# Time mixing of a two-layer block: three operations moved to ScalarE, new orders of work, preparation spread over the first turns, the experts' first fetch issued earlier

**Trace summary.** How to read it: one execution, slowest core, us unless ns; L and a number is a source line. 1 busy time by engine, 2 the same in 40 slices (tenths; PEclk the granted TensorE clock), 3 DMA queues, 4 the chain that set the end, 5 groups by cost and what they waited for, 6 DMA issues and landing times. The chain is left out here.

```text
span 1452.9 us, 34419 instructions
## 1 busy us (share of the span) xinstructions
PE 1224.0 (84%) x13103; PEld 1101.8 (76%) x13103; DVE 1019.6 (70%) x2722; ACT 615.0 (42%) x1713; POOL 751.8 (52%) x1038
## 2 busy tenths in 40 slices
PE   3888888888885688888888787269999999999995
PEld 2567777777774477777777776269999999999995
DVE  4279999999985578878778775436666766667664
ACT  1224444444431255445455453135454545545451
POOL 0144445444443344466566563635666566575652
PEclk9779999999997699999999998579999999999998
DMA  7400000000002100001111011123433434334332
GB/s 112 154 13 2 3 3 3 3 2 3 3 2 68 26 19 23 23 15 23 23 23 23 16 23 23 29 74 64 87 74 77 103 77 81 70 81 103 48 48 23
DMA packets 77617, 60.67 MB, mean 42 GB/s; under 512 B 37354, under 2 KB 71694, under 8 KB 77454
## 3 DMA queue, kind: packets, MB, share of 16 engines
q1 hardware_dynamic: 55118, 36.93, 10.0%
q0 software_dynamic: 19968, 21.14, 9.2%
q10 hardware_dynamic: 2368, 0.40, 0.2%
HBM read 38.44 MB, written 19.99 MB: 40 GB/s over the span
## 5 line engine op out<-in xcount | busy, mean ns | idle before, releaser
L2082 ACT ACTIVATE d_hid<-banks,expert_b 128x246 f32<-128x246 f32 x320 | 131.4, 463 | 217.2 <-PE banks L2113 212.5
L1951 POOL DMA_INDIRECT out<-d_res,d_who x80 | 129.7, 1621 | 153.3 <-DVE d_res L2039 128.2
L2011 DVE TENSOR_TENSOR d_hid_lower<-d_hid,d_hid_upper 128x492 fp32r<-128x492 f32 x160 | 102.8, 670 | 127.0 <-ACT d_hid_upper L2074 127.0
L2113 PE MATMUL banks<-d_xg_upper,d_w_upper 128*128 128x246 f32 x640 | 180.8, 282 | 8.7 <-DVE d_xg_lower L2002 5.2
L2131 PE MATMUL banks<-d_w_upper,d_hid_upper 128*123 128x256 f32 x640 | 183.2, 286 | 0.0
L2113 PE MATMUL banks<-d_xg_lower,d_w_upper 128*128 128x246 f32 x640 | 180.6, 282 | 0.0
L2131 PE MATMUL banks<-d_w_lower,d_hid_upper 128*123 128x256 f32 x640 | 180.2, 281 | 0.0
L2113 PE MATMUL banks<-d_xg_upper,d_w_lower 128*128 128x246 f32 x640 | 180.1, 281 | 0.0
L2131 PE MATMUL banks<-d_w_upper,d_hid_lower 128*123 128x256 f32 x640 | 179.6, 281 | 0.0
L582 POOL TENSOR_TENSOR a_kq<-a_kq,a_tot 128x128 f32<-128x128 f32 x192 | 86.5, 457 | 127.5 <-PE banks L974 115.3
L2113 PEld LDWEIGHTS banks<-d_xg_upper,d_w_upper 128*128 128x128 f32 x640 | 123.2, 192 | 10.5 <-issue 6.7
(11 more groups left out here) (286 smaller groups left out, 3272.4 us busy)
## 6 DMA issues: line engine op xcount, KB each, us to landing
expert_w<-in_L_ffn_W SPq DMA_DIRECT2D x16, 1024.0 KB, 5.4
x_stream<-in_L_attn_query SPq DMA_DIRECT2D x64, 64.0 KB, 2.3
out<-b_x SPq DMA_DIRECT2D x64, 64.0 KB, 4.7
normed<-y_stream SPq DMA_DIRECT2D x64, 64.0 KB
y_stream<-in_L_wmod SPq DMA_DIRECT2D x1, 1536.0 KB, 6.9
d_who<-lists,get POOLq DMA_INDIRECT x80, 2.7
d_rows<-normed,d_who POOLq DMA_INDIRECT x80, 2.8
out<-d_res,d_who POOLq DMA_INDIRECT x80
```

The source lines that it names most:

```text
L1951: pool.indirect_dma_start(out=out[:, :], out_offset=bass.IndirectOffsetOnAxis(ap=token(n, i), axis=0), in_=res[n % 2][:, i, :], in_offset= ...
L2011: dve.tensor_tensor(hs[slot % 2][1][:, fs, :], hid[:, fs, :], hs[slot % 2][0][:, fs, :], ALU.subtract).then_inc(HD[f"lower{j}"], 1)
L2082: act.activation(hid[:, f, :], m.bank[1 + j][:, (f % 2) * GROUP:(f % 2 + 1) * GROUP], ACT.Gelu_apprx_tanh, bias=m.b1[s][:, f:f + 1]).then_ ...
L2113: last = pe.matmul(m.bank[1 + f // 2][:, (f % 2) * GROUP:(f % 2 + 1) * GROUP], w1[w][:, k, f * P:(f + 1) * P], xg[slot % 2][x][:, k * GROU ...
```

**Starting point.**

- time, median of 3: 1450.41 us (1450.33 to 1450.54)
- the profiled execution's own time: 1454.7 us
- its span: 1452.9 us
- PE / DVE / ACT / POOL busy: 84% / 70% / 42% / 52%
- granted TensorE clock, mean: 0.93
- states written in the time mixing (line 718): first at 113.4 us, last at 462.8 us, 32 of them
- first instruction of the stage after: 463.5 us
- first matmul of the experts: 953.5 us

**Task.**

```python
def step(S, inputs):                    # over 2048 steps, 2 batches, 4 heads of 64
    rt, kt, vt, wt = inputs
    kv = kt[..., :, None] * vt[..., None, :]
    y = jnp.einsum('bhi,bhij->bhj', rt, S + u[None, :, :, None] * kv)
    S = wt[..., :, None] * S + kv       # the state's decay
    return (S, y)
...
mod = (_silu(L0_c) @ L0_wmod).reshape(L0_c.shape[0], 6, 1, -1)   # 6 x 256 per layer and batch
h = _layernorm(x, axis=-1) * (1 + ca) + sa
x = x + ga * _L0_attn_ref(h, ...)
...
buf = buf.at[eidx, pos_c].add(...)      # tokens sent to experts
h = gelu(einsum('ecd,edf->ecf', buf, W1) + b1)
ye = einsum('ecf,efd->ecd', h, W2) + b2
```

**Patch.** The last level's scaling of queries (from VectorE) and of keys (from GpSimd) and the state's decay (from VectorE) become scaled copies on ScalarE, four each per tile. All five orders of work change, and some lags with them. Of layer 0's modulation only two of the four remaining vectors are still made as full rows; the preparation's pieces are spread over turns 1 to 5 at up to three places of TensorE's turn, and its loads are issued in another order. At the end of the stage before the experts, GpSimd sends the last tiles' entries two tiles per turn, then names and fetches the first group's rows; ScalarE and VectorE split the first expert's first matrix there too.

```diff
             def last_level(which):
+                half, side = LEVELS[5], 1 if which == "rp" else 0
+                src = rp if which == "rp" else kq
+                def work(t):
+                    act.wait_ge(*E("l5", t))
+                    act.wait_ge(*D("tot4", t))
+                    view = src[t % S][:, :, :].rearrange("p k (n two s) -> p (k n) two s", two=2, s=half)
+                    for n in range(KH * BATCH):
+                        dec = tots[t % S][5][:, 2 * n + 1 - side:2 * n + 2 - side]
+                        last = act.activation(view[:, n, side, :], view[:, n, side, :], ACT.Copy, scale=dec)
+                    last.then_inc(A[f"{which}5"], 1)
...
+            def decayed(t):
...
+                for b in range(BATCH):
+                    for k in range(KH):
+                        n = k * BATCH + b
+                        last = act.activation(sdec[:, b, k, :], state[(t - 1) % 2][:, b, k, :], ACT.Copy,
+                                              scale=tots[t % S][6][:, n:n + 1])
...
-            in_turn([(dt_of, 3), (kt_of, 6), (ew_of, 3), (y_of, 6), (modulated, 1), (decay, 3), (r_and_k, 3), (mt_of, 1),
-                     (ru_of, 3), (carry, 0), (v_of, 3), (prepare, 1)], TILES)
+            in_turn([(ru_of, 3), (last_queries, 5), (v_of, 3), (mt_of, 1), (last_keys, 5), (carry, 0), (dt_of, 2),
+                     (ew_of, 2), (r_and_k, 2), (decayed, 5), (kt_of, 5), (modulated, 0), (decay, 2), (y_of, 5),
+                     (prepare, 0)], TILES)
```

VectorE's order, and TensorE's:

```diff
-            in_turn([(decayed, 7), (total(0), 4), (kept(5), 6), (mix(3), 3), (next_state, 7), (kept(2), 5), (aggr, 1),
-                     ...
-                     (shift, 1), (first_mix, 1), (queries(5), 5), (queries(2), 4), (prepare, 0)], TILES)
+            in_turn([(diagonal, 4), (queries(3), 5), (kept(0), 4), (total(1), 4), (aggr, 1), (mix(2), 3),
+                     ...
+                     (mix(0), 2), (next_state, 6), (stats_of, 0), (total(0), 3), (prepare, 0)], TILES)
...
-            in_turn([(kT_of, 6), (mixes, 2), (y_of, 6), (l4, 5), (l1, 4), (hT_of, 1), (r_and_k, 3), (l5, 5), (l2, 4),
-                     (kv_of, 6), (m_of, 1), (v_of, 3), (d_of, 2), (l3, 4), (l0, 3), (w_of, 2), (prepare, 0)], TILES)
+            in_turn([(w_of, 3), (mixes, 2), (prepare(0), 0), (l1, 4), (l4, 5), (kT_of, 6), (hT_of, 1),
+                     (prepare(1), 0), (l2, 4), (l5, 5), (y_of, 6), (l3, 4), (v_of, 3), (m_of, 1), (kv_of, 6), (l0, 3),
+                     (d_of, 2), (r_and_k, 2), (prepare(2), 0)], TILES)
```

The modulation on TensorE before and after (turn and place in brackets):

```diff
-                if t == 0:
-                    pe.wait_ge(q.mod0_in, 16)
-                    pe.wait_ge(*QD("cb0", 0))
-                    pair_of(0, 1, m.bank[2])
-                    pair_of(0, 2, m.bank[3])
+                    if (t, place) == (1, 1):
+                        pe.wait_ge(q.mod0_in, 16)
+                        per_channel_half(0)
...
+                    if (t, place) == (2, 0):
...
+                                last = pe.matmul(m.bank[7][:, n * CH:(n + 1) * CH], q.cb[:, 0, k, :],
+                                                 q.wmod[0][:, k, i * CH:(i + 1) * CH], start=(k == 0), stop=(k == KH - 1))
```

The end of GpSimd's work in the stage before the experts:

```diff
+            def per_turn(last):
+                return 2 if last >= TILES - 9 else 1
...
-                    if last + u - first == t:
+                    if last + (u - first) // per_turn(last) == t:
                         send_tile(u)
...
+            pool.wait_ge(*HP("xb", TILES - 1))
+            for s in range(2):
+                pool.memset(m.res[s], 0.0).then_inc(m.emptied, 1)
+            pool.wait_ge(*CD("get", 0))
+            pool.wait_ge(m.put_done, 16 * TILES * TOPK)
+            name_rows(pool, m, r, 0)
+            pool.wait_ge(m.rows_done, 16 * TILES * BATCH)
+            fetch_rows(pool, m, r, 0)
```

More of the change, by code:

```diff
@@ L222, in alloc_mix, with alloc_turn, sem, name_rows @@
     m.dmask = sb("dmask", [P, 2, KH * STEPS])
+def alloc_turn(nc, ctx, m):
+    def sem(name):
+        return ctx.enter_context(nc.semaphore(name))
+    at = HELD * 2
+    m.rows = [m.x[:, 2 * s:2 * s + 2, :] for s in range(HELD)]
+    m.res = [m.x[:, at + 2 * s:at + 2 * s + 2, :] for s in range(2)]
+    m.w1s = [ctx.enter_context(nc.sbuf_tensor(f"d_w1_{part}", [P, KH, HIDDEN], FP32R))
+             for part in ("upper", "lower")]
+    m.who = [ctx.enter_context(nc.sbuf_tensor(f"d_who{s}", [P, 2, ENTRY], FP32)) for s in range(HELD)]
+    m.who_in = [sem(f"d_who_in{s}") for s in range(HELD)]
+    m.rows_in = [sem(f"d_rows_in{s}") for s in range(HELD)]
+    m.emptied = sem("d_emptied")
+    m.W1A = Steps(sem("w1_act"), "upper0 upper1")
+    m.W1D = Steps(sem("w1_dve"), "lower0 lower1")
+def name_rows(pool, m, r, n):
+    for i in range(2):
+        pool.indirect_dma_start(
+            out=m.who[n % HELD][:, i, :], out_offset=None, in_=r.lists[:, :],
+            in_offset=bass.IndirectOffsetOnAxis(ap=m.get[:, 2 * n + i:2 * n + i + 1], axis=0))\
+            .then_inc(m.who_in[n % HELD], 16)
+def token_of(m, n, i):
+    return m.who[n % HELD][:, i, TOKEN:TOKEN + 1].bitcast(I32)
+def fetch_rows(pool, m, r, n):
+    pool.wait_ge(m.who_in[n % HELD], 32 * (n // HELD + 1))
+    for i in range(2):
+        pool.indirect_dma_start(
+            out=m.rows[n % HELD][:, i, :], out_offset=None, in_=r.rows[:, :],
+            in_offset=bass.IndirectOffsetOnAxis(ap=token_of(m, n, i), axis=0)).then_inc(m.rows_in[n % HELD], 16)
+def half_of(ap, i):
+    n = ap.shape[1] // 2
+    return ap[:, i * n:(i + 1) * n, :].rearrange("p k c -> p (k c)")
 def load_w1(sp, nc, m, a, e, s):
@@ L489, in time_mix @@
         ready = sem("a_ready")
[L491 to L499, removed]
+        D = Signals(sem, "a_dve", a="stats aggr ve xhat xx xxx", b="xf1 xf3 xf0 xf2",
+                    c="tot0 diag cp0 tot1 tot2 rp0 cp1 rp1 rp2 cp2", d="rp3 tot3 cp3 tot4 tot5 rp4 cp5", e="state")
+        G = Signals(sem, "a_pool", a="rstd", b="add3 add0 add1 add2", c="kq0 kq1 kq2", d="kq3 kq4")
+        A = Signals(sem, "a_act", a="carry hT mt", b="dt ew r k decay ru v", c="rp5 kq5 sdec kt y")
+        E = Signals(sem, "a_pe", a="hT m x", b="d k w v l0", c="l1 l2 l3", d="l4 l5", e="kT own y kv")
+        QE = Steps(sem("prepare_pe"), "cm mod0 mod10 mod11 mod12 wvt d wob r w0t wf")
+        QD = Steps(sem("prepare_dve"), "cb0 cb1 ab0 ab1 cm0 cm1 wo lnbb size0 sign0 big0 gate0 d1 wob r1 w0t size1 sign1 "
                                        "big1 gate1 nbeta bvg")
-        QA = Steps(sem("prepare_act"), "mod01 mod02 mod10 mod11 mod12 wvt wf")
+        QA = Steps(sem("prepare_act"), "mod0 mod10 mod11 mod12 wvt wf")
         QP = Steps(sem("prepare_pool"), "bf one1 one2")
@@ L686, in work @@
                     if i == 0:
-                        dve.wait_ge(*E("l0", t))
                         dve.wait_ge(*D("diag", t))
+                    elif i == 1:
+                        dve.wait_ge(*E("l1", t))
+                        if t:
+                            dve.wait_ge(*E("l4", t - 1))
+                    elif i == 2:
+                        dve.wait_ge(*E("l2", t))
+                        if t:
+                            dve.wait_ge(*E("l5", t - 1))
                     elif i == 3:
@@ L704, in kept @@
                 return work
[L706 to L713, removed]
             def next_state(t):
                 dve.wait_ge(*E("kv", t))
-                dve.wait_ge(*D("sdec", t))
+                dve.wait_ge(*A("sdec", t))
                 dve.tensor_tensor(state[t % 2][:, :, :, :], sdec[:, :, :, :],
@@ L745, in prepare @@
                         last.then_inc(QD[f"ab{n}"], 1)
-                if t == 1:
+                if t == 2:
+                    dve.wait_ge(*QE("cm", 0))
+                    n = KH * BATCH
+                    dve.tensor_copy(m.cm[:, 0, :, :].rearrange("p k b -> p (k b)"), m.bank[4][:, CH:CH + n])\
+                       .then_inc(QD["cm0"], 1)
+                    dve.tensor_scalar_add(m.cm[:, 1, :, :].rearrange("p k b -> p (k b)"),
+                                          m.bank[4][:, CH + n:CH + 2 * n], 1.0).then_inc(QD["cm1"], 1)
+                if t == 3:
                     dve.wait_ge(q.small_in, 112)
@@ L754, in prepare @@
                     gates(0)
[L755 to L762, removed]
-                    dve.wait_ge(*QE("r", 0))
[L764 to L769, removed]
+                if t == 4:
+                    dve.wait_ge(*QE("wob", 0))
+                    dve.tensor_copy(q.d1[:, :], m.bank[7][0:RANK, 0:CH]).then_inc(QD["d1"], 1)
+                    dve.wait_ge(*QD("gate0", 0))
+                    dve.tensor_tensor(m.wob[:, :], m.bank[7][:, CH:2 * CH], m.mod[0][:, 2, :], ALU.mult)\
+                       .then_inc(QD["wob"], 1)
+                    dve.wait_ge(*QE("r", 0))
+                    dve.tensor_copy(q.r1[:, :], m.bank[6][0:UDIM, 0:CH]).then_inc(QD["r1"], 1)
+                if t == 5:
+                    dve.wait_ge(*QE("w0t", 0))
+                    dve.wait_ge(*QA("wvt", 0))
```

(127 more changed lines are left out.)

150 lines of the change are left out of this document (41 added, 109 removed).

**Estimate beforehand.** The prediction took VectorE to bound the time mixing's full turns, then TensorE after the change. It summed 1450 - 22 (turns) - 14 (fill) - 9 (turn to the experts) = 1405 us, between 1387 and 1422.

**Outcome.** Run time went down by 4.5%.

The changed kernel takes 1386.43 us, the median of 4 runs (1384.59 to 1388.86), against 1450.37 us before: a ratio of 0.955, 95% interval 0.9533 to 0.9568. That is 64 us less where 45 were forecast, just outside the range.

A forecast was written before the change was run, and what follows sets the result against it.

The forecast's parts named there:

- VectorE sets the pace, 11.2 us a turn, 10.3 of them busy: Full turns of the time mixing before the change: VectorE as bound, busy 10.3 of 11.2 us, TensorE 9.7, ScalarE 4.9.
- The offload takes 0.94 us from VectorE and leaves TensorE the bound: Full turns: moving query scaling (0.48 us) and state decay (0.46) leaves VectorE 9.4 us, below TensorE's 9.7.
- A turn of about 10.4 us, 0.8 less, over 27 turns 22 us: Full turns of the time mixing: TensorE bound with some waiting, 0.8 us less per turn, 22 us over 27 turns.
- In the fill TensorE waits 10.4 us for the modulation's matrix and spends 6.7 us on its wide matmuls; 14 us come back: Fill: moving the wait later and halving eight matmuls frees up to 13 us; with other waits and lag, 14 us.
- 9 us at the turn to the experts: Last entry's issue to first transpose, 20.2 us: earlier naming and fetching, and fewer entries queued last, return 9 us.
- The rival, a ScalarE busy 9.6 us a turn that comes late: Full turns: late decayed state or last level's queries lengthen turns by 1 us, giving 1459 us; slower had chance 0.05.

**Why the prediction was right in its direction and 19 us short.**

The main cause of the outcome is the full turn of the time mixing: it went from 11.86 to 10.31 us, and 46.9 of the 68.7 us between the two profiled executions lie between the first and the last tile's output. Two things shorten it. Three operations left VectorE, which was the bound. And the new orders of work keep VectorE's operations apart from GpSimd's additions, so that the same operations take less time. With the first alone the turn was 10.89 us. With the second alone it was 10.58 us, and VectorE's busy time fell from 10.90 to 9.17 us a turn at the same work.

- **"VectorE sets the pace, 11.2 us a turn, 10.3 of them busy"**: the engine is right, the size wrong. The turn was taken as 225 us over 20 state decays; but decays counted between two cuts can be one too many. Start to start, 25 turns before took 11.86 us each, and VectorE was busy 10.9 us of each.
- **"The offload takes 0.94 us from VectorE and leaves TensorE the bound"**: the first half is right. With the offload alone, in the old orders, the turn was 10.89 us, 0.97 less, and the time 1421.99 us, 30 us less. The second half came true only with the new orders: with the offload alone VectorE was still busy 10.1 us of a turn and TensorE 10.0, with the new orders alone 9.2 and 9.9.
- **"A turn of about 10.4 us, 0.8 less, over 27 turns 22 us"** is the step that failed: the turn became 1.55 us shorter, and the stretch from the first to the last output 46.9 us. That 10.4 lies close to the 10.31 measured is luck. It was worked out from a turn that was 0.66 us too short; the same 0.94 us taken from the true 11.86 gives about 10.9, which is what the offload alone measured. The term behind the other 0.6 us was put at nothing without a reason: that the new orders would shorten the rest of VectorE's work. With the moved work put back and the new orders kept, the kernel took 1394.65 us, and VectorE was busy 1.7 us less in a turn with all its old work.
- **Where these 1.7 us come from.** The means of the rows before (0.48 us for a scaling) were read as the price of the work; a good part was time lost beside GpSimd. In the kernel before, a scaling of queries with none of GpSimd's additions or scalings beside it took 277 to 279 ns, one beside an addition alone 762 to 771 ns. In the new orders none of the scalings meets an addition, and their mean fell from 503 to 321 ns. Per turn they fell from 2.8 to 1.9 us, the products of decays from 1.8 to 1.2 and the normalized tile from 0.8 to 0.5, while the state's decay, which now meets an addition, grew from 0.4 to 0.9. A cut in GpSimd's work alone does the same: in the kernel before with GpSimd's additions cut to an eighth and VectorE's work untouched, the scalings' mean was 356 ns, the normalized tile took 403 ns and not 829, the turn 10.78 us, and the time fell by 36 us (one run). The operation that reads PSUM for one input stayed at 337 to 346 ns in every kernel. The Trainium skill, page "SBUF — State Buffer", section "Who interferes with whom", says that a VectorE instruction with two inputs in SBUF contends with a GpSimd instruction that reads SBUF, that `tensor_scalar` can in its two-port mode, and that one with at most one SBUF input outside that mode doesn't. The numbers of the scalings and of the operation on PSUM agree. For the normalized tile, a `tensor_scalar`, the stretching agrees; that it runs in the two-port mode no run shows (with nothing beside it it took 411 to 414 ns, as long as a `tensor_tensor` of that size).
- **The gains don't add.** From the first to the last tile's output the offload alone saves 26.6 us (354.7 to 328.1), the orders alone 39.4 (to 315.3), both 46.9 (to 307.8). With both, VectorE is busy 8.1 of 10.3 us and TensorE 96%: the rest of what VectorE gives up is idle. Relieving TensorE of 0.5 us of mixes in the changed kernel took 0.2 us off the turn, and cutting GpSimd's additions to an eighth there took 0.06, so TensorE comes first and another way stands close behind.
- **"In the fill TensorE waits 10.4 us for the modulation's matrix and spends 6.7 us on its wide matmuls; 14 us come back"**: 14.6 us came back, but not in this way, so the close number is partly luck. The first tile's output came at 106.8 us before and at 92.2 after. The end of the wait did not move: TensorE had only 0.7 us of other work to put ahead of it and stood until 21.2 us, as before (21.3). The halved matmuls took 3.2 us, as foreseen. What the prediction did not have is the clock: the twelve wide matmuls of the other layer's modulation kept TensorE busy 10.5 us before and 5.8 us after, and the granted clock from 36 to 75 us rose from 0.72 to 0.82. With the new orders and preparation but without the offload the first output came at 93.4 us, so most of it is theirs; in another execution with the time mixing of before it came at 104.5 us, so some 2 us of this can be chance. Which of the order of loads, the fewer matmuls, the clock and the shorter lags brought how much was not tried.
- **"9 us at the turn to the experts"**: 6.7 us with that part alone (1445.45 against 1452.15). The fetch and the split of the weights moved ahead as foreseen, but the change of block still stands between GpSimd's last DMA issue and the first matmul (5.9 us).
- **The rival, a ScalarE busy 9.6 us a turn that comes late, did not come in the new orders.** ScalarE is busy 143.26 / 200 x 10.31 = 7.4 us. The twelve copies were priced at 4.7 us and take about 3.0: they are of 0.31 to 0.36 us and overlap, four of them in about 1 us. TensorE's waits in the full turns name none of them. With the offload alone, in the old orders, they do: TensorE waited about 0.4 us in most turns for the scaled keys, and that kernel was still 30 us faster.

The changed kernel with GpSimd's additions cut to an eighth was 8.6 us faster than the changed kernel; its turns explain 2 us of that at most, and the rest stays open.

**What to carry to other kernels.**

Take a turn's length start to start from one operation that occurs once a turn. Where VectorE is the bound and the same operation's durations spread from 277 to 771 ns, as before this change, look at what GpSimd does at that moment: moving operations in the order gave back more here (39 us between the first and the last output) than moving three of them to another engine (27 us). And price two cures of one bottleneck together, against the next engine's busy time, since beyond it neither helps.

**What the runs showed of the hardware.**

- GpSimd's additions stretch VectorE's operations with two inputs in SBUF: a 128x128 scaling took 277 to 279 ns with none of GpSimd's additions or scalings beside it and 762 to 771 ns beside an addition, and an operation on 4 elements took 0.64 us beside an addition and 0.20 us beside a short one.
- The granted clock of TensorE dipped in full turns of the kernel before, where TensorE was busy 87%, and not in the changed one, where it was busy 96% and the clock 1.00 throughout. In the kernel before, the windows around one such dip, and ahead of them the same stretch of the turn before:

```profile
302.00:305.30 3.30, 2.22 (x57) 1.84 (x58) 3.30 (x13) 0.65 (x3) 1.58 (x4) 1.00 0.00 0
...
313.70:317.00 3.30, 2.21 (x57) 1.84 (x58) 3.30 (x13) 0.65 (x3) 1.58 (x4) 1.00 0.00 0
317.00:320.00 3.00, 3.00 (x34) 2.52 (x33) 2.90 (x9) 0.90 (x3) 1.89 (x3) 0.59 0.00 0
320.00:323.00 3.00, 2.93 (x65) 2.79 (x64) 1.68 (x7) 1.56 (x6) 0.82 (x2) 0.84 0.03 5
```

From 317 to 320 us the clock is near its lower level (1.2 of 2.4 GHz), after 3.3 us in which TensorE was busy 2.2, and that turn took 12.46 us instead of 11.71. The turn before had the same 3.3 us (2.22 busy) and no dip, so this stretch alone does not tell which turns dip; that stays open. Four of the 25 full turns were longer, 12.5 or 12.6 us, which is most of the 0.15 us between the usual turn and the mean (11.86). The kernel with the offload alone had a clock of 1.00 from 110 to 350 us, with TensorE busy 92%.
- At the change of block to the experts, where GpSimd's last instruction issues an indirect DMA, no engine worked for about 6 us (from 931.4 to 937.4 us before, from 877.0 to 882.8 after). Between the time mixing and the second stage, where it doesn't, the next stage's first instruction came 0.3 us after the last state was written (463.18 to 463.46 us). That the DMA makes the difference was not tried.
